# Layer-0 attention of a two-layer cross-attention kernel: unsplit tiles, stacked queries, moved keys and norms

### Which function is being tuned?

```python
def _L0_xattn_ref(Q, K, Wq_d, W_qk, Wkv_d, Wv_u):
    C_q = Q @ Wq_d                                   # 512 -> 64
    C_kv = K @ Wkv_d                                 # 512 -> 32
    CqWqk = (C_q @ W_qk).reshape(b, n, H, LKV)       # H = 16, LKV = 32
    scores = jnp.einsum('bnhl,bkl->bhnk', CqWqk, C_kv) / jnp.sqrt(LKV)
    attn = jax.nn.softmax(scores, axis=-1)
    V_up = (C_kv @ Wv_u).reshape(b, nkv, H, HD)
    out = jnp.einsum('bhnk,bkhd->bnhd', attn, V_up)
    return out.reshape(b, n, H * HD)

def _L0_ffn_ref(x, gate_w, base_w, base_b, lora_A, lora_B):
    ...
    result = jnp.einsum('bsd,od->bso', x, base_w) + base_b
    ...
    return result + SCALING * lora_out

x = x + _L0_xattn_ref(_layernorm(x), ctx, ...)
x = x + _L0_ffn_ref(_layernorm(x), ...)
x = x + _L1_xattn_ref(_layernorm(x), ctx, mask, ...)
x = x + _L1_ffn_ref(_layernorm(x), ...)
```

### Which lines change?

In each pair tiles 5 and 12 are no longer split: TensorE multiplies their exponentials as they are, in fp32, and ScalarE makes no high half and nobody a low half of them. All other tiles get their low half from GpSimd. The latent queries are stored stacked in 128 partitions, the rounded value above and its remainder below, and the weights are split, so that the queries are two fp32r products for each head in place of one in fp32. The four products of a chunk of next keys stand in four successive steps. The norms, transposes and latent queries of batches 1 to 3, and two norms of the feed-forward part, are made inside pairs. GpSimd adds the bias to x; the bias product is gone. The first products of layer 1 stand ahead of the end of the feed-forward part, and the loop over batches in layer 1 is written out four times.

```diff
-        LOW_DVE = (4, 10)
+        WHOLE = (5, TT - 1)
-        Y0_AT = {p: TT * (p + 1) + 3 for p in range(ALL_PAIRS - 1)}
+        Y0_AT = {p: TT * (p + 1) + 4 for p in range(ALL_PAIRS - 1)}
-        V0_AT = {4 * b + c: TT * (PAIRS * (b - 1) + 3 + c) + 10 for b in range(1, B) for c in range(4)}
+        V0_AT = {4 * b + c: TT * (PAIRS * (b - 1) + 3 + c) + 2 for b in range(1, B) for c in range(4)}
+        X_PAIR = {1: 0, 2: 1, 3: 6}
+        X_AT = {2 * b + i: TT * X_PAIR[b] + 9 + 2 * i for b in X_PAIR for i in range(2)}
+        C_AT = {b: TT * (X_PAIR[b] + 1) + (1 if b == 1 else 2) for b in X_PAIR}
+        LN_PAIR = {**X_PAIR, B: ALL_PAIRS - PAIRS, B + 1: ALL_PAIRS - PAIRS + 1}
+        STAT_AT, ROOT_AT, NORM_AT = [{n: TT * LN_PAIR[n] + t for n in LN_PAIR} for t in (1, 4, 6)]
...
         def batches(eng, run):
-            with eng.Fori(0, B - 1) as b:
-                run(b, True)
-            run(B - 1, False)
+            for b in range(B):
+                run(b, b < B - 1)
...
+            for i in range(2):
+                sp.dma_start(wqd_sb[:, :, i * LQ:(i + 1) * LQ], wqd).then_inc(dma_wqd, 16)
+            load_wqk(0)
+            sp.dma_start(wdkv_sb, wdkv).then_inc(dma_wdkv, 16)
             load_ctx(0)
-            sp.dma_start(wqd_sb, wqd).then_inc(dma_wqd, 16)
...
+            def bias(b):
+                pool.wait_ge(dve_xn, QT * (B + b + 1))
+                if b == 0:
+                    pool.wait_ge(dma_ffn, 64)
+                pool.tensor_tensor(xs[b], xs[b], strided(baseb_sb, 0, (0, QT), (1, D)), ALU.add).then_inc(pool_bias, 1)
...
             def queries0(p, bank):
                 for j in range(2):
-                    ins = pe.matmul(ps[:, bank, j * S:(j + 1) * S], wqk_sb[0:LQ, p % PAIRS // 2, 2 * (p % 2) + j, :],
-                                    cqT[0:LQ, p // PAIRS, :], start=True, stop=True)
+                    dst = ps[:, bank, j * S:(j + 1) * S]
+                    pe.matmul(dst, wqk_hl[0][:, k, 2 * (p % 2) + j, :], cq[:, b, :], start=True, stop=False)
+                    ins = pe.matmul(dst, wqk_hl[1][0:LQ, k, 2 * (p % 2) + j, :], cq[0:LQ, b, :], start=False, stop=True)
...
             def values0(k):
...
+                if whole(k):
+                    pe.wait_ge(act_e, k + 1)
+                    pe.matmul(ps[:, Y, :], raw(keys), p_f[k % RING0][0:n], start=t == 0,
+                              stop=t == TT - 1).then_inc(pe_av0, 1)
                 else:
-                    pe.wait_ge(pool_l0, pool_before(k) + 1)
-                keys = v0[p // PAIRS % 2][0:n, t, :]
-                pe.matmul(ps[:, Y, :], keys, p_hi[k % 4][0:n], start=t == 0, stop=False)
-                pe.matmul(ps[:, Y, :], keys, p_lo[k % 4][0:n], start=False,
-                          stop=t == TT - 1).then_inc(pe_av0, 1)
+                    i = split_before(k)
+                    pe.wait_ge(pool_l0, i + 1)
+                    pe.matmul(ps[:, Y, :], keys, p_hi[i % 4][0:n], start=t == 0, stop=False)
+                    pe.matmul(ps[:, Y, :], keys, p_lo[i % 4][0:n], start=False,
+                              stop=t == TT - 1).then_inc(pe_av0, 1)
...
-                    for n in placed(K0_AT, s):
-                        misc_free(("K", n))
-                        keys0(n, n % 4, MISC, range(KT))
+                    for k in range(KT):
+                        for n in placed(K0_AT, s - k):
+                            if k == 0:
+                                misc_free(("K", n))
+                            keys0(n, n % 4, MISC, [k])
...
+                    for n in placed(X_AT, s):
+                        misc_free(("X", n))
+                        transpose_half(n)
+                    for b in placed(C_AT, s):
+                        misc_free(("C", b))
+                        latent_queries(b, MISC)
...
-                        pe.matmul(ps[:, bank, :], ones[0:1, :], baseb_sb[0:1, :], start=False, stop=False)
...
                     base(b)
+                pe.wait_ge(pool_split, 2)
+                pe.wait_ge(pool_ctx, len(PIECES))
+                pe.wait_ge(dve_ffn, QT * (B - 1))
+                for t in range(KV_EARLY):
+                    kv_tile(t, 0)
                 weighted(B - 1)
+                pe.wait_ge(act_lw, B * QT)
+                pe.wait_ge(dve_xnT, 2)
+                pe.wait_ge(pool_split, SPLIT0)
+                for q, pair in Q1_FIRST + list(Q1_STEPS.values()):
+                    queries1(q, pair, q)
                 adapters(B - 1)
...
             attention0()
-            norm2(0)
-            norm2(1)
+            norm2(2)
             gating(0)
-            norm2(2)
+            norm2(3)
             gating(1)
             residual(0)
-            norm2(3)
             gating(2)
+            norm3(0)
             residual(1)
-            norm3(0)
+            residual(2)
+            xnT_low()
             gating(3)
-            residual(2)
             norm3(1)
-            xnT_low()
             residual(3)
```

More of the change, by code:

```diff
@@ L108, in xattn_ffn_kernel @@
         ctx_f = [spare(i * KT * NKP, KT, NKP) for i in range(2)]
-        wqk_sb = spare(wo_at, BLK0, GRP, P)
+        wqk_f = spare(wo_at, BLK0, GRP, P)
+        wqk_hl = [take("r", BLK0, GRP, P, at=wq_at + i * BLK0 * GRP * P) for i in range(2)]
+        cq = take("r", B, S, at=wkv_at)
         wdkv_sb = spare(xnT_at, KT, P)
-        wqd_sb = spare(xnT_at + KT * P, KT, LQ)
-        xn_scr = [spare(pT_at + i * KT * S, KT, S) for i in range(4)]
+        wqd_sb = spare(xnT_at + KT * P, KT, 2 * LQ)
+        xn_scr = [spare(pT_at + i * KT * S, KT, S) for i in range(2)]
         nat3 = [spare(pT_at + (2 + i) * QT * D, QT, D) for i in range(2)]
@@ L308, in placed, with whole, split_before @@
             return [p for p in at if at[p] == s]
[L310 to L319, removed]
+        def whole(k):
+            return k % TT in WHOLE
+        SPLIT_TILES = [k for k in range(STEPS0) if not whole(k)]
+        def split_before(k):
+            return k // TT * (TT - len(WHOLE)) + sum(1 for t in range(k % TT) if t not in WHOLE)
+        XT = (4, 5)
         RES_BANKS = [(2, 3), (6, 7)]
@@ L351, in xattn_ffn_kernel @@
         dma_wqd = sem("dma_wqd")
-        dma_wqk = sem("dma_wqk")
+        dma_wdkv = sem("dma_wdkv")
+        dma_wqk = [sem(f"dma_wqk{k}") for k in range(BLK0)]
+        act_wqk = sem("act_wqk")
+        pool_wqk = sem("pool_wqk")
+        dve_ch = sem("dve_ch")
+        pool_bias = sem("pool_bias")
         dma_ffn = sem("dma_ffn")
@@ L528, in _, with load_wqk @@
             sp.dma_start(xs[0], rows_of(x[0])).then_inc(dma_x[0], 16)
-            sp.dma_start(wdkv_sb, wdkv).then_inc(dma_const, 16)
+            for i in range(2):
+                sp.dma_start(wqd_sb[:, :, i * LQ:(i + 1) * LQ], wqd).then_inc(dma_wqd, 16)
+            def load_wqk(k):
+                for i in range(2):
+                    sp.dma_start(wqk_f[i * LQ:(i + 1) * LQ, k], wqk[k]).then_inc(dma_wqk[k], 16)
+            load_wqk(0)
+            sp.dma_start(wdkv_sb, wdkv).then_inc(dma_wdkv, 16)
             load_ctx(0)
-            sp.dma_start(wqd_sb, wqd).then_inc(dma_wqd, 16)
-            for k in range(BLK0):
-                sp.dma_start(wqk_sb[0:LQ, k], wqk[k]).then_inc(dma_wqk, 16)
+            for k in range(1, BLK0):
+                load_wqk(k)
             for b in range(1, B):
@@ L728, in _ @@
             pool.wait_ge(pool_k0, 4)
-            for n in range(B):
-                root_of_variance(n)
[L731 to L753, removed]
+            root_of_variance(0)
+            for k in range(BLK0):
+                wqk_low(k)
+            for k in range(STEPS0):
+                if not whole(k):
+                    low0(k)
+                for n in placed(ROOT_AT, k):
+                    pool.wait_ge(pool_l0, split_before(k + 1))
+                    root_of_variance(n)
+            pool.wait_ge(pool_l0, len(SPLIT_TILES))
+            bias(0)
+            bias(1)
+            root_of_variance(6)
+            split_chunk(1, 16, pick(wkv_hl, every, 0), kv_raw(1), tmp_next()).then_inc(pool_split, 1)
+            root_of_variance(7)
+            split_chunk(0, 16, pick(wkv_hl, every, 1), kv_raw(0), tmp_next()).then_inc(pool_split, 1)
+            bias(2)
+            bias(3)
+            ctx_low(0, 1)
+            ctx_low(1, 2)
+            root_of_variance(8)
+            split_chunk(1, 32, pick(wq_hl, every, 0), q_raw(1), tmp_next()).then_inc(pool_split, 1)
+            ctx_low(2, 3)
+            split_chunk(0, 32, pick(wq_hl, every, 1), q_raw(0), tmp_next()).then_inc(pool_split, 1)
+            for i in range(3, 8):
+                ctx_low(i, i + 1)
+            for n in range(9, 12):
+                root_of_variance(n)
             assert tmp_used[0] == TMP_A
@@ L775, in block_splits @@
                         pool.wait_ge(pool_rk, blk * TT + (t + 1))
-                    if edge:
-                        for i in range(2):
+                        if edge and t in XN_LOW:
```

(129 more changed lines are left out.)

68 lines of the change are left out of this document (39 added, 29 removed).

### Where does the old version spend its time?

The page is one execution under the profiler, slowest core; times in us unless marked ns, Lnnn a source line. Parts: engine busy times, 40 slices in busy tenths (PEclk is TensorE's granted clock), DMA queues, the critical chain, the costliest instruction groups (busy, mean ns, idle before and its releaser), DMA issues.

```text
span 4073.2 us, 77870 instructions
## 1 busy us (share of the span) xinstructions
PE 3832.3 (94%) x24652; PEld 3391.8 (83%) x24652; DVE 2515.4 (62%) x4987; ACT 2061.2 (51%) x4965; POOL 1420.0 (35%) x1758
## 2 busy tenths in 40 slices
PE   6888887899999999999999999999999998799999
PEld 4666665699999889999989999989999998688887
DVE  5667674566666666666666666666666666533333
ACT  4788785355555545555555555555555554111111
POOL 3777786322232322322243222233223222222231
PEclk9999999899999999999999999999999999799999
DMA  4000000201011110110111100021001101211110
GB/s 150 33 1 1 33 1 11 79 26 31 26 38 34 64 43 26 38 34 26 36 70 39 34 26 31 29 80 38 31 26 34 38 26 33 92 46 46 46 46 21
DMA packets 50927, 159.34 MB, mean 39 GB/s; under 512 B 7521, under 2 KB 7649, under 8 KB 50658
## 3 DMA queue, kind: packets, MB, share of 16 engines
q1 hardware_dynamic: 50786, 157.58, 11.6%
HBM read 150.22 MB, written 7.34 MB: 39 GB/s over the span
## 4 chain that ended last, share of the span: by engine, by line
PE 84%; DVE 8%; issue 4%; ACT 2%; POOL 1%; DMA 1%; SPq 0%; DVEq 0%; POOLq 0%; ACTq 0%
PE ps L853 63%; PE ps L1165 9%; DVE arena_r L1697 3%; PE ps L962 2%; DVE arena_f L1756 2%; PE ps L925 2%; PE ps L963 1%; PE ps L946 1%; PE ps L1267 1%; ACT arena_r L1408 1%; PE ps L896 1%; PE ps L984 1%; DVE arena_f L1762 1%; PE ps L1282 1%; PE ps L1095 1%
## 5 line engine op out<-in xcount | busy, mean ns | idle before, releaser
L853 PE MATMUL ps<-arena_r 128*128 128x256 f32 (+4 forms) x17808 | 2950.0, 319 | 41.4 <-DVE arena_r L1697 13.6
L853 PEld LDWEIGHTS ps<-arena_r 128*128 128x128 f32 (+1 forms) x17808 | 2542.9, 188 | 273.4 <-DVE arena_r L1697 25.4
L1408 ACT ACTIVATE arena_r<-ps 128x512 fp32r<-128x512 f32 (+6 forms) x1546 | 702.9, 470 | 720.0 <-PE ps L1165 378.6
L1697 DVE TENSOR_TENSOR arena_r<-ps,arena_r 128x512 fp32r<-128x512 f32 (+5 forms) x1466 | 750.4, 525 | 479.1 <-ACT arena_r L1408 466.3
L1730 DVE CUSTOM_DVE_ANT_0 arena_f<-ps,arena_f 128x801 f32<-128x801 f32 (+1 forms) x512 | 523.4, 1022 | 262.9 <-PE ps L853 238.2
L1165 PE MATMUL ps<-arena_f 128*128 128x128 f32 (+1 forms) x3328 | 505.4, 274 | 40.0 <-DVE arena_r L1697 21.5
L674 POOL CAST arena_r<-arena_f 128x512 fp32r<-128x512 f32 x196 | 121.3, 619 | 1120.1 <-PE ps L853 962.3
L1525 ACT ACTIVATE arena_f<-arena_f 128x1601 f32<-128x1601 f32 x256 | 417.9, 1632 | 130.4 <-DVE arena_f L1734 130.2
L1165 PEld LDWEIGHTS ps<-arena_f 128*128 128x128 f32 (+1 forms) x3328 | 378.6, 140 | 59.7 <-DVE arena_r L1697 29.8
L706 POOL TENSOR_TENSOR arena_r<-arena_f,arena_r 128x512 fp32r<-128x512 f32 (+1 forms) x238 | 319.1, 1357 | 114.8 <-ACT arena_r L1408 111.7
L1756 DVE TENSOR_REDUCE arena_f<-ps 128x1 f32<-128x800 f32 (+1 forms) x256 | 252.2, 988 | 161.4 <-PE ps L925 160.0
(11 more groups left out here) (127 smaller groups left out, 3287.2 us busy)
## 6 DMA issues: line engine op xcount, KB each, us to landing
arena_f<-in_wq SPq DMA_DIRECT2D x66, 512.0 KB, 3.7
arena_f<-in_wo SPq DMA_DIRECT2D x64, 512.0 KB, 3.7
spare<-in_ctx_t SPq DMA_DIRECT2D x32, 800.5 KB, 7.2
arena_f<-in_wg SPq DMA_DIRECT2D x17, 512.0 KB, 3.7
arena_f<-in_wu SPq DMA_DIRECT2D x17, 512.0 KB, 4.6
arena_f<-in_wd SPq DMA_DIRECT2D x17, 512.0 KB, 5.4
arena_f<-in_wk SPq DMA_DIRECT2D x33, 256.0 KB, 3.7
arena_f<-in_wv SPq DMA_DIRECT2D x33, 256.0 KB, 2.6
```

What stands on the lines that cost most here:

```text
L853: ins = pe.matmul(dst, left[a], right[c], start=start and n == 0, stop=stop and n == len(parts) - 1)
L1408: return act.activation(dst, src, ACT.Copy, **kw)
L1697: return dve.tensor_tensor(dst, src, raw(hi), ALU.subtract)
```

### What were the times without the change?

| | before |
|---|---|
| time, median of three runs | 4079.75 us (4072.93 to 4080.19) |
| time of the profiled execution | 4075.11 us |
| span of the profile | 4073.2 us |
| PE busy | 3832.3 us (94%) |
| DVE busy | 2515.4 us (62%) |
| ACT busy | 2061.2 us (51%) |
| POOL busy | 1420.0 us (35%) |
| granted TensorE clock, mean | 0.986 |

### Faster or slower?

Run time went down by 2.6%.

The changed kernel takes 3971.51 us (median of four runs, 3968.55 to 3972.16); the kernel before took 4079.05 us beside it (4072.93 to 4080.19). The ratio is 0.9738, with a 95% interval of 0.9721 to 0.9755: 107.5 us faster, at a predicted 86 (4080 less 3994) and inside the range. The profiled execution has a span of 3966.8 us, against 4073.2.

The account below looks back on a forecast made before the run. The prediction held that no single engine bounds the layer-0 pair loop, TensorE waiting for VectorE's late low halves. Savings of 30, 28, 8, 14 and 6 us sum to 86; 4080 minus 86 gives 3994 us, range 3955 to 4040.

Parts of the forecast that it names:

- The main cause: Layer-0 pairs: removing VectorE's two late low halves, about 1 us each, saves about 1.5 us in twenty pairs, 30 us.
- The stated floor: Layer-0 pair: GpSimd keeps 11 tiles, so 14.6 us is the least a pair can take; about 15.9 expected.
- The stacked fp32r queries: Layer-0 pairs: stacking the queries should return most of the 0.8 us per pair of added fp32 TensorE work.
- The spread of the keys: Layer-0 pairs with next keys: key products over four steps save about 2.3 us in each of 12 pairs, 28 us.
- The sum over the pairs: Layer 0's 32 pairs: 30 us from pairs without next keys, 28 from those with, less 10 of moved work.
- the norms, transposes and latent queries moved in: Layer-0 pairs: work of batches 1 to 3 moved from the start adds 10 us of TensorE work inside pairs.
- The start: Before the first pair: moving work of batches 1 to 3 into pairs saves 18 us there, net 8.
- The feed-forward part: Eight one-row bias products vanish, two norms and the first layer-1 products move into waits: 14 us saved.
- Layer 1: Three batch boundaries: unrolling takes perhaps 2 us of 2.30 us of issue at each, 6 us saved.
- The rival: Layer-0 pairs: TensorE is the limit, fp32 tiles add 0.8 us in 32 pairs; 4096 us; slower by over 0.2%: 0.04.

### Why was the prediction right, and where its terms were off?

The direction, the size and the main reason were right: 3994 us was predicted, 3971.5 measured. Several terms were right in size for another reason than the one given, or off in both directions, and that they nearly add up is in part luck.

**The main cause** is that VectorE's two late low halves left the pair loop of layer 0; it is worth 51 to 61 of the 107.5 us. With that part alone (two tiles as fp32 products, no low half by VectorE) the kernel before went from 4080.3 to 4029.4 us; with that part alone taken back, the changed kernel went from 3971.5 to 4032.3 us. Between two pairs without next keys lie 17.46 us before, 15.69 after and 17.49 with the low halves back. The prediction's reading was that each low half stood in the chain of waits for about 1 us, with TensorE waiting; TensorE was busy for 41.44 of 48 us in such pairs, and after the change for 47.00 of 47. The work that TensorE took on instead, 0.86 us for an fp32 product of 512 columns in place of two of 0.23 us, is 0.8 us per pair, less than the waits that went. The Trainium skill, "FP8 and Floating Point Precision", section "TensorE Precision Notes", says that a true fp32 product makes four passes through the array; 0.86 against 0.23 us, 3.7 times, is near that.

It was not ScalarE's two copies fewer: with both copies put back into the changed kernel, unused, it took 3973.1 us, though ScalarE was then busy for 110.87 of 120 us.

**The stated floor was the wrong engine.** The prediction took GpSimd's 11 low halves, 14.6 us, as the floor of a pair and expected 15.9 us without saying what the rest is. The pair is 15.69 us, near enough, but TensorE is what is full; GpSimd is busy for 41.73 of 47 us. The trace before already held the right floor: TensorE's 41.44 us in 48 are 15.1 us per pair, and 0.8 us of added work makes 15.9.

**The stacked fp32r queries return nothing.** This step failed: two fp32r products for each head in place of one in fp32 were to give back most of the 0.8 us of the fp32 tiles. Four fp32r products of 256 columns take 1.05 us in the chain, the two fp32 products 1.06 us, and the kernel with fp32 queries took 3973.3 us. The fp32r products follow each other 0.31 us apart although each is half as wide as one that takes 0.23 us. The records show the weight load of such a product starting when the product starts (403.85 us for both), where a 512-column product has its load 0.23 us ahead; a load of 0.19 us and half of 0.23 us make the 0.31 us. The Trainium skill, "TensorE: Matmul & The Clock Gate", section "LDWEIGHTS (loading the stationary operand)", says that a load's time goes by its columns and not by its rows; the 64-row and the 128-row loads agree, with medians of 183 and 186 ns. Half the rows therefore saved no load time.

**The spread of the keys was the wrong cause, and its term right by luck.** The prediction put the extra 4.3 us of a pair with next keys down to the four key products standing in one step, and gave spreading them 2.3 us in each of 12 pairs. A pair with a full chunk of next keys did get 2.3 us shorter (21.72 to 19.39 us), but with the keys in one step again it takes only 0.15 us more, and the changed kernel took 3975.2 us, 3.7 more. About half of what these pairs gained came from the unsplit tiles and half from the rest of the change: the four pairs that make the keys of one batch took 84.1 us before, 78.8 with the unsplit tiles alone, 78.4 with everything but them, and 74.5 with both. By elimination the other half lies mostly in the later outputs and the moved values of keys, which were not undone by themselves. The count was off as well: nine pairs carry a full chunk, not twelve; the last chunk of a batch has only 65 columns.

**The sum over the pairs** came out near, 50.0 us for 48, by terms that offset each other. Nine pairs of 2.3 us, three with the small chunk of about 2.4 (19.20 to 16.82 us) and twenty of 1.77 are about 64 us; by subtraction the norms, transposes and latent queries moved in cost some 14 us where 10 was estimated. The start gave 13.8 us where 18 was estimated, so that move brought about nothing where 8 us were expected.

**The feed-forward part was undersized**, 14 us against 23.6. The eight bias products were read rightly (8.4 us), and the wait at the start of this part, from the last outputs to the first low-rank product, went from 8.4 to 2.8 us, 5.6 less; together these are the 14. What was missed is the clock: from 677 to 742 us of the kernel before the granted clock was 0.86 of full speed, in the feed-forward part after (608 to 661 us) it is 0.97, and the low-rank products of a batch (eight, 16 in the records) take 2.09 us, in the first 3.51, where they took 3.0 to 4.0. So 4.9 us of the gain lie in these unchanged products, and 1.9 more in the products that add the low-rank results (8.8 to 6.9 us over the four batches). Before, the granted clock fell to the lower of its two levels (1.2 GHz, against 2.4) at the start of this part and after each of TensorE's three pauses between batches; after, in the same products, it was low only at the start. Why is open: the three pauses are 2.29 us long in both kernels. The pause at the start is shorter (4.6 to 0.8 us) and the one-row bias products are gone, but no run separates these.

**Layer 1 was undersized most**, 6 us against 19.0. The prediction took 2 us off at each of three batch boundaries, out of the 2.30 us that TensorE waits at the loop's jump. There are two such jumps, and it did not count what follows: the block after the jump took 89.62 us against 83.3 in the middle of a batch, and the block before the boundary 86.41. The trace shows where the 6.3 us went: TensorE waited 1.36 and 2.30 us at the jump, with one product between, and then made the next 43 matmuls of the trace in 7.4 us, at a granted clock that had fallen to 0.50. With the loop put back, the changed kernel took 3978.9 us: unrolling is worth 7.4 us, of which about 3.4 at two jumps. There TensorE waits once, for 1.15 us, the clock stays at 1.00, and 44 of the same kinds take 5.4 us. So the other 4.7 us at each jump are the second wait and the low clock behind it; they, and part of the 1.6 us at each of three boundaries, went with the rest of the change. The only other part that touches the boundary is that the next batch's x is split into its halves earlier in the last block; it was not undone by itself, so how the second wait went away stays open.

**The rival** of the prediction, that TensorE is the real limit before and the fp32 work only adds, is refuted by the kernel with the low halves back: its TensorE has less to do in each pair, and it is 60.8 us slower.

### What carries over to other kernels?

When no engine is full, look for the operation in the chain of waits that stands between two busy engines, and price its removal by the wait, not by its work: here 0.8 us more of TensorE work per pair bought 1.8 us of time, because an engine that was waiting did it. A change of that kind ends when the engine that took over the work is full, here TensorE at 47.00 of 47 us; then spreading work over steps brings little (3.7 us for the spread keys). Estimate the floor of the new loop from the busy time of each engine before, plus the work that it takes over: for TensorE that gave 15.9 us here, and 15.69 were measured. Before replacing a narrow fp32 product by two fp32r ones, compare their pieces in the chain of waits: at 256 columns there was no gain. And when two parts of a change touch the same stretch, run each without the other: the spread of the keys looked right by its size and was not the cause.

### What was not expected of the hardware?

VectorE's minimum of four elements, which closes the maxima of a pair, took 1.234 us in the median before and 0.318 us after, for the same shape. It was 1.236 us with the low halves back, 0.324 us with the unsplit tiles alone and 0.500 us with ScalarE's copies back. The records show what sets it: in the kernel before, 30 of the 32 minima begin while GpSimd is making a low half, and each of these ends 0.02 to 0.03 us after that low half ends; the other two took 0.165 us. In the kernel after, those that begin during a low half end with it as well (to 0.06 us), but nearly half of them begin only 0.98 us into it, and few 0.05 us. So the length goes with the moment at which the minimum begins, which the low halves of VectorE shifted. VectorE's own low halves show the same: 63 of the 64 begin during one of GpSimd's and end 0.55 to 0.60 us after it, so that they take 0.68 to 1.72 us, and GpSimd's next low half takes 1.47 to 1.77 us in place of 1.29. Two such places in the timeline of the kernel before (start us, duration us, engine, line):

```profile
534.30 1.27 POOL L706 TENSOR_TENSOR arena_r<-arena_f,arena_r 128x512 fp32r<-128x512 f32 x1
534.35 1.25 DVE L1762 TENSOR_TENSOR arena_f<-arena_f 128x4 f32<-128x4 f32 x1
...
539.39 1.28 POOL L706 TENSOR_TENSOR arena_r<-spare,arena_r 128x512 fp32r<-128x512 f32 x1 [1.33 <-ACT arena_r L1408]
540.14 1.08 DVE L1697 TENSOR_TENSOR arena_r<-spare,arena_r 128x512 fp32r<-128x512 f32 x1
540.63 1.74 POOL L706 TENSOR_TENSOR arena_r<-arena_f,arena_r 128x512 fp32r<-128x512 f32 x1
```

The Trainium skill, "SBUF — State Buffer", section "SBUF: two separate sides", says that VectorE with two inputs in SBUF and a GpSimd instruction that reads SBUF exclude each other for the whole of an instruction; the minimum and the low half have both inputs there, and these records agree. So about half of a VectorE low half (1.07 us in the median), and most of a long minimum, was waiting for GpSimd; the minimum stood in the chain before too, and how much of the 1.8 us of a pair is due to it was not measured apart.

The blocks of layer 1 in the middle of a batch are 83.2 us each in the changed kernel and 83.3 in the looped ones, with the same work in them. That is not the loop alone: with the loop put back, the blocks of the last batch, which stand outside it, take 83.4 us.
